# Attention inside a fused transformer layer: first scores of two heads share a pair of banks and one maxima instruction

### Which function is being tuned?

```python
xn = layernorm(x)                                    # x: [8, 2048, 1024]
# attention: 16 heads of 64, rotary q and k, causal
scores = einsum('bhqd,bhkd->bhqk', q, k) * 64**-0.5
scores = where(causal, -inf, scores)
attn = softmax(scores)                               # exp(s - rowmax(s)) / sum
y1 = einsum('bhqk,bhkd->bhqd', attn, v).reshape(B, T, C) @ Wo.T
# mixture of experts: 8 experts, the top 2 of each token, silu(h1) * h2
x = x + y1 + ffn(xn, Wg, W1, W2, W3)
```

### Which lines change?

The first scores of two heads, same queries and same keys, are written to two adjacent banks, and one VectorE instruction reduces both to two maxima. Two such pairs of banks rotate (banks 0 to 3) where 3 single banks did. Second scores get banks 4 and 5 where they had 3 to 5. The counts of semaphores follow. `max_rows` takes one turn of a pair. The value projections move to banks 4 to 7, so that one of them waits (`v_rk`) until VectorE has copied the ranks out of bank 7. A pair is issued at every second group, both its matmuls in a row, and the pieces of `attended` are placed by pairs of heads.

```diff
@@ -97,7 +97,7 @@
 
 NPAIRS = HCH * NPAIR
 NUNIT = 8 * NBLK
-CH_HALF = sum(NH * n_ch(q) + 1 for q in range(NB))
+CH_HALF = sum(NH // 2 * n_ch(q) + 1 for q in range(NB))
 GR_HALF = sum(NH * n_ch(q) for q in range(NB))
 
 
@@ -222,6 +222,7 @@
         d_out2 = [sem(f"d_out2{i}") for i in range(8)]
         g_zero, g_ones = sem("g_zero"), sem("g_ones")
         v_step = sem("v_step")
+        v_rk = sem("v_rk")
         v_var, v_xn, v_xb, v_gs = sem("v_var"), sem("v_xn"), sem("v_xb"), sem("v_gs")
         v_mask, v_dm, v_rt = sem("v_mask"), sem("v_dm"), sem("v_rt")
         a_sd, a_xnr, a_xnf, a_e2 = sem("a_sd"), sem("a_xnr"), sem("a_xnf"), sem("a_e2")
@@ -294,7 +295,7 @@
                     for b in range(2):
                         e.dma_start(xw[b][:], x_in[b * 128:(b + 1) * 128, :]).then_inc(d_xw[b], 16)
                 for p in range(NB):
-                    e.wait_ge(v_mx, half * CH_HALF + groups_until(p, NH) + n_ch(p + 1) + p + 1)
+                    e.wait_ge(v_mx, half * CH_HALF + groups_until(p, NH) // 2 + n_ch(p + 1) + p + 1)
                     e.dma_start(mr_d[half * NB + p], mrow[:]).then_inc(d_mw, 16)
                     e.wait_ge(d_mw, 16 * (half * NB + p + 1))
                     if half == 1 and p == 0:
@@ -579,7 +580,9 @@
                 b, n = u // 2, u % 2
                 if n == 0 and b >= 2:
                     e.wait_ge(a_v, b - 1)
-                o = 1536 + (b % 2) * 1024 + n * 512
+                if u == 3:
+                    e.wait_ge(v_rk, 1)
+                o = 2048 + (b % 2) * 1024 + n * 512
                 for k in range(KC):
                     r = e.matmul(pp[:, o:o + 512], xn[:, k * T + b * 128:k * T + (b + 1) * 128],
                                  wv[k][:, n * 512:(n + 1) * 512], start=k == 0, stop=k == KC - 1)
@@ -587,27 +590,28 @@
                     r.then_inc(p_v, 1)
 
 
-            def scores(p, h, c):
+            def scores(p, hp, c):
                 nonlocal n1
                 q = ORDER[p]
                 w = min(512, (q + 1) * 128 - c * 512)
                 last = c == n_ch(p) - 1
-                o = (n1 % 3) * 512
-                if n1 >= 3:
-                    e.wait_ge(v_mx, n1 - 2)
-                r = e.matmul(pp[:, o:o + w], qa_ht[:, h, q * 128:(q + 1) * 128],
-                             ka_ht[:, h, c * 512:c * 512 + w], start=True, stop=not last)
-                if last:
-                    r = e.matmul(pp[:, o + w - 128:o + w], i128b[:], tri[:, 0:128],
-                                 start=False, stop=True)
+                if n1 >= 2:
+                    e.wait_ge(v_mx, n1 - 1)
+                for s in range(2):
+                    o = (n1 % 2) * 1024 + s * 512
+                    r = e.matmul(pp[:, o:o + w], qa_ht[:, hp * 2 + s, q * 128:(q + 1) * 128],
+                                 ka_ht[:, hp * 2 + s, c * 512:c * 512 + w], start=True, stop=not last)
+                    if last:
+                        r = e.matmul(pp[:, o + w - 128:o + w], i128b[:], tri[:, 0:128],
+                                     start=False, stop=True)
                 r.then_inc(p_s1, 1)
                 n1 += 1
 
             def max_rows(half, p):
                 nonlocal n1
-                o = (n1 % 3) * 512
+                o = (n1 % 2) * 1024
                 e.wait_ge(v_nm, half * NB + p + 1)
-                e.wait_ge(v_mx, n1 - 2)
+                e.wait_ge(v_mx, n1 - 1)
                 e.transpose(pp[0:8, o:o + 128], nm[:, (p % 4) * 8:(p % 4) * 8 + 8],
                             i128f[:]).then_inc(p_s1, 1)
                 n1 += 1
@@ -629,9 +633,9 @@
             def turned(half, p, h, c):
                 nonlocal n2
                 q = ORDER[p]
-                o = (3 + n2 % 3) * 512
-                if n2 >= 3:
-                    e.wait_ge(a_ex, n2 - 2)
+                o = (4 + n2 % 2) * 512
+                if n2 >= 2:
+                    e.wait_ge(a_ex, n2 - 1)
                 for kb in range(c * 4, min(c * 4 + 4, q + 1)):
                     oo = o + (kb - c * 4) * 128
                     r = e.matmul(pp[:, oo:oo + 128], ka_ht[:, h, kb * 128:(kb + 1) * 128],
@@ -690,14 +694,15 @@
                         if h == 0 and p == NB:
                             max_rows(half, NB - 1)
                         for c in range(max(n_ch(p), n_t)):
-                            if c < n_ch(p):
-                                scores(p, h, c)
-                                if h == 0 and p > 0 and c == n_ch(p) - 1:
+                            u = (h * n_ch(p) + c) // 2
+                            if c < n_ch(p) and (h * n_ch(p) + c) % 2 == 0:
+                                scores(p, u // n_ch(p), u % n_ch(p))
+                                if u == n_ch(p) - 1 and p > 0:
                                     max_rows(half, p - 1)
                             if c < n_t:
                                 turned(half, i, h, c)
                             if (half == 0 and ROUTE <= p and i < 0
-                                    and 6 + (n1 - n_route) * 26 // 72 > n_v and n_v < 2 * NB):
+                                    and 6 + (n1 - n_route) * 26 // 36 > n_v and n_v < 2 * NB):
                                 project_v(n_v)
                                 n_v += 1
                 for g in range((half + 1) * GR_HALF - LAG, (half + 1) * GR_HALF):
@@ -885,7 +890,7 @@
                         if b == 11:
                             e.wait_ge(v_rt, 2)
                         e.wait_ge(p_v, b + 1)
-                        o = 1536 + (b % 2) * 1024
+                        o = 2048 + (b % 2) * 1024
                         e.copy(va_bh[:, b, :, 0:64],
                                pp[:, o:o + 1024].rearrange("p (h c) -> p h c", h=16)).then_inc(a_v, 1)
                 for p in range(NB):
@@ -1104,7 +1109,8 @@
                 step(e.tensor_tensor(oh2, ta, cb(cm), ALU.is_equal))
                 e.tensor_tensor(maskv, oh1, oh2, ALU.add).then_inc(v_mask, 1)
                 e.wait_ge(p_rank, 1)
-                step(e.tensor_copy(rank[:], rank_ps))
+                e.tensor_copy(rank[:], rank_ps).then_inc(v_rk, 1)
+                e.wait_ge(v_rk, 1)
 
                 def col(i, w=8):
                     return st8[:, i * 8:i * 8 + w]
@@ -1177,13 +1183,15 @@
             n1 = 0
             cm_hc = cmx[:].rearrange("p (s h c) -> p s h c", s=4, h=NH)
 
-            def maxima(p, h):
+            def maxima(p, hp):
                 nonlocal n1
                 for c in range(n_ch(p)):
                     w = min(512, (ORDER[p] + 1) * 128 - c * 512)
-                    o = (n1 % 3) * 512
+                    o = (n1 % 2) * 1024
                     e.wait_ge(p_s1, n1 + 1)
-                    e.reduce_max(cm_hc[:, p % 4, h, c:c + 1], pp[:, o:o + w], axis=AX.X).then_inc(v_mx, 1)
+                    e.reduce_max(cm_hc[:, p % 4, hp * 2:hp * 2 + 2, c],
+                                 pp[:, o:o + 1024].rearrange("p (s w) -> p s w", s=2)[:, :, 0:w],
+                                 axis=AX.X).then_inc(v_mx, 1)
                     n1 += 1
 
             def neg_max(p):
@@ -1226,14 +1234,14 @@
                     p = i + AHEAD[half]
                     if p == ROUTE and half == 0:
                         route()
-                    for h in range(NH):
+                    for hp in range(NH // 2):
                         if p < NB:
-                            maxima(p, h)
-                        if h == 0 and 0 < p <= NB:
+                            maxima(p, hp)
+                        if hp == 0 and 0 < p <= NB:
                             max_rows(half, p - 1)
-                        if h == 2 and i > 0:
+                        if hp == 1 and i > 0:
                             attended(half, i - 1, 1)
-                        if h == 6 and i >= 0:
+                        if hp == 2 and i >= 0:
                             attended(half, i, 0)
                     if p < NB:
                         neg_max(p)
```

### What does the profiler show before the change?

One profiled execution on the slowest core, in us unless ns is written; L12 is line 12 of the kernel. 1 busy time (PEld: TensorE's weight loads), 2 busy tenths in 40 slices (PEclk: granted clock), 3 DMA queues, 4 the chain that ended last, 5 costly groups with the idle time before them and its releaser, 6 DMA issues.

```text
span 2135.4 us, 45311 instructions; the slowest of 8 cores (2106.6 to 2135.4 us)
## 1 busy us (share of the span) xinstructions
PE 1854.8 (87%) x18121; PEld 1301.0 (61%) x18121; DVE 1014.8 (48%) x1973; ACT 712.8 (33%) x1402; POOL 240.0 (11%) x353
## 2 busy tenths in 40 slices
PE   4897979999679998997899999999999899499860
PEld 3453437864247865786788888888888444244320
DVE  5777698638798832221122222222222456255544
ACT  2452238975148975332333323333333000000000
POOL 3001220000010000100101010101010000011105
PEclk9898999999699999999999999999999999799885
DMA  9882556679446568799797978788785578999998
GB/s 202 177 156 55 124 130 117 96 101 111 68 78 93 101 191 294 144 165 204 161 167 147 171 147 177 145 165 151 154 159 152 190 264 281 329 319 316 309 331 276
DMA packets 120925, 380.13 MB, mean 178 GB/s; under 512 B 13572, under 2 KB 39684, under 8 KB 113684
## 3 DMA queue, kind: packets, MB, share of 16 engines
q0 software_dynamic: 39024, 172.15, 47.3%
q1 hardware_dynamic: 58084, 133.77, 19.5%
q10 hardware_dynamic: 23616, 71.31, 9.9%
HBM read 444.52 MB, written 125.70 MB: 267 GB/s over the span
## 4 chain that ended last, share of the span: by engine, by line
PE 59%; DMA 22%; DVE 12%; issue 3%; ACT 2%; POOL 1%; SPq 1%; ACTq 0%; DVEq 0%; POOLq 0%
PE pp L778 19%; DMA hid_d<-hst 7%; DVE cmx L1186 7%; PE pp L782 7%; PE pp L817 6%; PE pp L550 4%; PE pp L637 4%; DMA out<-ya 4%; DMA yb<-y_d,slots 3%; PE pp L624 3%; PE pp L598 3%; PE pp L716 3%; PE pp L758 2%; PE pp L584 2%; DMA hq<-hid_d 2%
## 5 line engine op out<-in xcount | busy, mean ns | idle before, releaser
L778 PE MATMUL pp<-w,xgT 128*128 x4928 | 574.1, 273 | 1.0 <-DVE rs L1250 1.0
L778 PEld LDWEIGHTS pp<-w,xgT 128*128 128x128 bf16 x4928 | 468.8, 98 | 51.9 <-issue 1.5
L1260 DVE TENSOR_TENSOR hid<-sil,pp 128x256 bf16<-128x256 f32 x396 | 165.0, 421 | 619.3 <-ACT sil L934 619.3
L1186 DVE TENSOR_REDUCE cmx<-pp 128x1 f32<-128x512 f32 (+3 forms) x640 | 350.1, 601 | 78.9 <-PE pp L598 42.6
L899 ACT ACTIVATE pt<-pp 128x512 bf16<-128x512 f32 (+3 forms) x640 | 301.1, 540 | 145.0 <-PE pp L640 90.3
L817 PE MATMUL pp<-w,hq 128*128 x1232 | 280.4, 390 | 54.8 <-DMA w<-w_b 24.7
L934 ACT ACTIVATE sil<-pp 128x256 f32<-128x256 f32 x396 | 150.3, 386 | 433.1 <-PE pp L778 327.6
L598 PE MATMUL pp<-ka,qa 128*128 128x512 bf16 (+3 forms) x640 | 223.6, 364 | 58.5 <-DVE cmx L1186 38.7
L817 PEld LDWEIGHTS pp<-w,hq 128*128 128x128 bf16 x1232 | 121.5, 100 | 213.1 <-issue 79.4
L637 PE MATMUL pp<-qa,ka 128*128 128x128 bf16 x2176 | 217.6, 220 | 0.0
L624 PE MATMUL pp<-va,pt 128*128 128x65 bf16 x2176 | 172.4, 195 | 13.1 <-issue 8.2
(11 more groups left out here) (155 smaller groups left out, 1735.0 us busy)
## 6 DMA issues: line engine op xcount, KB each, us to landing
w<-w_l POOLq DMA_DIRECT2D x176, 512.0 KB, 16.7
w_b<-w_l POOLq DMA_DIRECT2D x44, 1024.0 KB, 11.4
w<-w_b ACTq DMA_DIRECT2D x34, 1024.0 KB, 13.9
hq<-hid_d SPq DMA_DIRECT2D x36, 768.0 KB, 9.4
hq<-hid_d SPq DMA_DIRECT2D x36, 640.0 KB, 8.6
hid_d<-hst SPq DMA_DIRECT2D x88, 256.0 KB, 11.3
y_d<-yac ACTq DMA_DIRECT2D x18, 1024.0 KB, 20.6
w<-w_b SPq DMA_DIRECT2D x10, 1024.0 KB, 22.3
```

The lines of the kernel that those rows point to most:

```text
L778: r = e.matmul(pp[:, po:po + 256], xgT[:, xo:xo + 128], w12[c % 2][k][:, bass.ds(v, 256)], start=k == 0, stop=k == KC - 1)
L1186: e.reduce_max(cm_hc[:, p % 4, h, c:c + 1], pp[:, o:o + w], axis=AX.X).then_inc(v_mx, 1)
L1260: e.tensor_tensor(hid[n % 4][:].rearrange("p (j s) -> p j s", j=2)[:, 0:w, :], sil[n % 2][:].rearrange("p (j s) -> p j s", j=2)[:, 0:w, :] ...
```

### How long did it take before?

| | |
|---|---|
| median of 3 runs | 2149.45 us (2140.48 to 2149.78) |
| the profiled execution, its own time | 2137.26 us |
| its span on the slowest core (core 5) | 2135.4 us |
| spans of the 8 cores | 2106.6 to 2135.4 us |
| busy: TensorE, VectorE, ScalarE | 87%, 48%, 33% of the span |
| maxima of first scores (line 1186, VectorE) | 640 instructions, 350.1 us, 601 ns each |
| exponentials of second scores (line 899, ScalarE) | 640 instructions, 301.1 us, 540 ns each |
| time in which VectorE's line 1186 waited for line 598 / 601 | 42.6 us / 34.9 us |

### Did it help?

Slower: a run takes 2.0% more time than it did.

The changed kernel took 2187.44 us (median of 6 runs), the kernel before beside it 2141.53 us: 46 us more, ratio 1.0196, 95% interval [1.0171, 1.022]. It is slower by about 2%, where 2138 us was forecast. The profiled execution has a span of 2182.8 us on its slowest core (core 2).

What follows compares the result with a forecast made beforehand. Attention was taken as bound by VectorE while first scores run ahead, then by TensorE and ScalarE together. 16 us saved on maxima against 5 us of new waits gave -11 us: 2138 us, range 2122 to 2158 us.

Steps and rivals of the forecast that it cites:

- VectorE is full while first scores run ahead, TensorE and ScalarE share the limit in flow: Attention's two bounds: VectorE busy 81.13 of 82 us in one stretch; later TensorE 76.30 and ScalarE 73.91 of 80 us.
- `turned` waits for the exponential one step earlier, an exponential takes about what TensorE needs for a group, most waits stay short, 4 us: Cost of two banks for second scores: TensorE's waits for 604 ns exponentials stay mostly short, estimated at 4 us.
- The alternative that the prediction named: Flowing stretches: each of 120 pairs starves ScalarE for 0.3 us, 36 us against 20 saved; 2165 us; slower by over 0.5%: 0.13.
- 150 ns of each second maxima instruction are fixed: 20 us, 16 kept: VectorE's two full stretches: 133 pairs times 0.15 us saves 20 us; 16 us kept, as TensorE can't follow near the end.
- 1 us for `max_rows` and the rank wait: Cost term in attention: `max_rows` and the wait for the ranks together lose 1 us.

### Why was the prediction wrong?

The main cause of the 46 us is that second scores have two banks instead of three. That edit alone costs 27.5 us (ratio 1.0113, interval 1.0041 to 1.0185). The order in which the change issues first scores, two heads in a row at every second group, costs 10.2 us alone. Both together cost 46.9 us, all of the loss, and merging the maxima instructions comes out at nothing. The attention part of the profiled executions, a median over the cores, says it with less noise: 598.1 us before, 624.7 with two banks, 608.3 with the order, 642.5 with both, 642.4 with the whole change.

In what follows, "lead" is the stretch of each half with first scores alone, "mid" the first four blocks of second scores, where VectorE is nearly full, and "flow" the rest of the half, where TensorE and ScalarE share the limit.

**The prediction's "VectorE is full while first scores run ahead, TensorE and ScalarE share the limit in flow": right.** It should have been the warning. TensorE was busy for 95% and ScalarE for 92% of a stretch in which they feed each other through three banks, so any new wait between them had little idle time to hide in.

**"`turned` waits for the exponential one step earlier, an exponential takes about what TensorE needs for a group, most waits stay short, 4 us": the step that failed.** The matmuls of `turned` waited 31.9 us for exponentials after the change and nothing before it, and with two banks alone flow grew by 34.7 us. The prediction compared the 604 ns of the exponential with TensorE's time per group. But the release of a bank needs the end of an exponential, and the next one on that bank can't start before the bank is rewritten. The chain of work of the changed kernel, followed back from its end, shows the loop late in the first half, where no first scores are issued at all (start us, us, what):

```profile
462.38 0.60 ACT pt L904
463.03 0.40 PE pp L641 x4
463.52 0.60 ACT pt L904
464.17 0.40 PE pp L641 x4
464.66 0.60 ACT pt L904
```

From exponential to exponential on the same bank it is 1.14 us: 0.60 for the exponential, 0.05 to the matmuls of `turned`, 0.49 from these to the next exponential. With two banks that is 0.57 us a group, whatever the engines could do. Over three banks the same loop would be 0.38 us a group (an estimate, 1.14 / 3), less than the 0.48 us that the engines need, and so it doesn't show: the next group is ready when an exponential comes to its end, and the two overlap. ScalarE's timeline on core 2, first of the kernel before (window 418 to 441 us) and then of the changed one (447 to 470 us), over the same two blocks of queries (start us, us for all, count, in brackets idle time of over 0.15 us before it):

```profile
417.49 23.92 ACT L899 ACTIVATE pt<-pp 128x512 bf16<-128x512 f32 x53
```

```profile
456.45 1.25 ACT L904 ACTIVATE pt<-pp 128x512 bf16<-128x512 f32 x3 [0.32 <-PE pp L641]
458.03 1.25 ACT L904 ACTIVATE pt<-pp 128x512 bf16<-128x512 f32 x3 [0.32 <-PE pp L641]
459.60 9.90 ACT L904 ACTIVATE pt<-pp 128x512 bf16<-128x512 f32 x18 [0.32 <-PE pp L641]
```

Before, 53 exponentials of mixed widths follow without such a gap. After, the block that ends at 459.60 us stops after every third one, and the next block, 16 groups that are all 512 wide, runs on at a slower pace. In these 16 the single starts are 0.48 us apart before, and after the change, once the loop has settled, 0.49 and 0.65 us in turn, the 1.14 us of the loop. From the first to the last it is 0.48 and 0.57 us a group, 0.09 us lost by each. Two banks alone give the same 0.57 us.

Narrow groups lose more. In the block that stops, each head has groups of 512, 512 and 128 keys. Their starts followed at 0.49, 0.48 and 0.35 us before, and follow at 0.49, 0.48 and 0.60 us after: the short exponential leaves ScalarE free early, but the bank for the next group isn't rewritten yet. Summed over flow from one start to the next (medians over the cores), the 384 groups of 512 keys went from 200 to 218 us and the 144 narrower ones from 55 to 87 us. Most of the loss stands behind the narrow groups.

The prediction took the recorded 604 ns as ScalarE's rate, and so saw nothing to lose. Before the change, the recorded durations in the 16 wide groups grew from 0.60 to 0.76 us while the starts stayed 0.48 us apart, an overlap of 0.10 us at first and of 0.28 us at the end. The Trainium skill, page "ScalarE: Activation LUTs", section "What ACT_TABLE_LOAD costs", states that back-to-back activations overlap by about 93 ns. The trace agrees at the start of that row, with 104 ns; further on the records overlap by more, and there the measurement decides.

The alternative that the prediction named, ScalarE starved in the flowing stretches at 2165 us, was the right stage and engine. It blamed the second matmul of a pair, though. The order alone costs 10.2 us, and with the two matmuls of a pair issued at successive groups the changed kernel is still 36.6 us slower than before.

**"150 ns of each second maxima instruction are fixed: 20 us, 16 kept": too large, in two steps.** Durations are not rates. In the kernel before, VectorE's timeline shows 24 maxima of 512 in a row:

```profile
262.73 14.41 DVE L1186 TENSOR_REDUCE cmx<-pp 128x1 f32<-128x512 f32 x24
```

Less the last one's 0.68 us, that is 13.73 us for 23, 0.597 us from start to start, though each lasts 0.681 us on average: 84 of the 150 ns were hidden already. After the change, rows of three, five and four pairs:

```profile
274.82 3.64 DVE L1192 TENSOR_REDUCE cmx<-pp 128x2 f32<-128x1024 f32 x3 [0.64 <-PE pp L602]
278.68 5.75 DVE L1192 TENSOR_REDUCE cmx<-pp 128x2 f32<-128x1024 f32 x5 [0.21 <-PE pp L605]
...
284.89 4.61 DVE L1192 TENSOR_REDUCE cmx<-pp 128x2 f32<-128x1024 f32 x4
```

In the last of them, (4.61 - 1.22) / 3 is 1.13 us a pair, so a pair saves 2 x 0.597 - 1.13 = 0.064 us and 133 pairs 8.5 us, not 20. The Trainium skill, page "Perfetto Trace Analysis", section "Optimizing Scalar/DVE Operations", puts the overhead of a VectorE instruction on PSUM at about 125 ns of engine time and the profiled latency at about twice that; here the part that counts was 64 ns, about half of the 125 ns, and the measurement decides. Second, the brackets above (0.64 and 0.21 us idle) show what a pair costs: its instruction can start only when both matmuls are done. Such waits took 1.9 us of VectorE's time in the mid stage of the first half and 1.2 us in that of the second, where the kernel before had none of over 0.15 us. Against the kernel with two banks and the new order, merging shortened the two mid stages by 1.2 and 2.3 us, 3.5 us together, and about as much was lost in the lead of the second half, between the halves and in flow.

**"1 us for `max_rows` and the rank wait": too small for what the order costs, which had no term of its own.** The lead of the first half took 6 us more in every kernel with the new order by pairs, also without the move of the value projections and without the wait for the ranks. What in the order does it was not tried. It isn't the two banks of second scores (90.6 us with them alone, 90.3 before), and it stays at 96.2 us when the two matmuls of a pair are issued at successive groups.

Everything behind attention was 10 us longer in the profiled execution of the changed kernel, and 2 to 7 us longer in the experiments. With one profiled execution each, that stays open.

### What carries over to other kernels?

Before a buffer is taken from a loop between two engines that are both nearly full (here 95% and 92%), add up the loop itself: full duration of the reader, its release, the write, the signal. Divided by the number of buffers it must stay below the average time from start to start that the engines reach now, narrow pieces included, and not below the duration of one instruction. And a saving from merging instructions is read from start-to-start times of instructions that follow at once, since part of every duration is already overlapped. Whether merged maxima pay with three banks for second scores was not tried: two pairs, three banks and the two of the attention output would be nine, and there are eight.

### What did the runs show of the hardware?

The records of VectorE's reductions out of PSUM overlap each other: they are 681 ns long, and one starts every 597 ns. ScalarE's exponentials of 512 columns are 604 ns long on average and follow every 0.48 to 0.49 us when their input is ready, but every 0.57 us on average in a loop over two banks. A recorded duration can grow without costing anything: along 16 exponentials it went from 0.60 to 0.76 us at an even 0.48 us from start to start. And part of a delay can come back: with two banks alone a wait of 9.7 us for a small store at the start of the second half fell to 0.6 us, as the store took 7.0 us where it had taken 16.2; why it was quicker isn't shown.
